# A DLRM tower with two CIN layers: slab 1's pair products are built from fields read back from HBM, gathers and weight loads are reordered, and TensorE adds two slots of the last tile

### Which function is being tuned?

```python
e = stack([tbl_f[ids[:, f]] for f in range(32)], axis=1)       # (1024, 32 fields, 32 dims)
x0 = e; prev = e; outs = []
for W in (filter_0, filter_1):                                 # (32*32, 128), (32*128, 128)
    z = einsum('bhd,bmd->bhmd', x0, prev).reshape(b, h * m, d)
    prev = relu(einsum('bpd,pn->bnd', z, W[0])); outs.append(prev)
z = sum(concatenate(outs, axis=1), axis=-1)                    # (1024, 256)
h = concatenate([z, dense_ctx], axis=1)                        # (1024, 272)
y = relu(relu(h @ W_top1 + b_top1) @ W_top2 + b_top2) @ W_top3
```

### What does the change do?

`EARLY` goes from 2 to 1: slab 1's fields are written to HBM and read back, and its products are multiplied from windows, with an fp32r matmul for its last chunk. The first two gathers of slab 1 follow slab 0's at once; slab 2's four gathers and slab 3's first two are asked for at steps 0 to 8. SyncE loads the w0 folds first, and W1's first piece after the first half of slab 0 has been gathered; VectorE, not GpSimd, adds the w0 folds. The first two tiles are summed by GpSimd alone, without the accumulating DMA. DVE waits for each window by itself. On the last tile, TensorE adds the last product slot to its PSUM sum, where VectorE added it to `part`, and one early piece of the dense layer comes after that sum.

```diff
-EARLY = 2
+EARLY = 1
-GATHER_AT = [1, 3, 5, 7]
+GATHER_AT = [0, 2, 4, 6, 7, 8]
+FIRST_BY_DMA = 2
+def by_dma(tile):
+    return FIRST_BY_DMA <= tile < BY_DMA
 def additions(tile):
-    return products - HALF_SLOTS - 1 if tile < BY_DMA else products - 1
+    return products - HALF_SLOTS - 1 if by_dma(tile) else products - 1
 EARLY_LEAD = {
-    1: LEAD | {"x0": [27], "multiply": [27, 25, 23, 21, 19], "copy": [24, 22, 20, 18, 16],
-               "transpose": [22, 20, 18, 17, 15], "layer 1": [13, 12, 11, 10, 9], "finish": [7], "low": [6],
-               "sum": [-17], "pairs": [], "last high": [], "last low": []},
-    EARLY: LEAD | {"pairs": [42, 39, 36, 33, 29], "last high": [27], "last low": [25], ...
-    EARLY + 1: LEAD | {"pairs": [50, 46, 42, 38], ...
+    1: LEAD | NO_TURN | {"x0": [22], "pairs": [20, 18, 16, 14, 12], "last high": [10], "last low": [9],
+                         "layer 1": [16, 14, 12, 10, 7], "finish": [5], "low": [4], "sum": [-17]},
+    2: LEAD | NO_TURN | {"pairs": [38, 36, 34, 32, 29], "last high": [27], "last low": [25], "layer 1": [26, 23, 20, 18, 15]},
+    3: LEAD | NO_TURN | {"pairs": [50, 46, 42, 38]},
-WARM_UP = [40, 6]
+WARM_UP = [40, 4]
-W1_HIGH = [2, 4, 6]
+W1_HIGH = [0, 2, 6]
-W0_LAST_AT = 3
-W0_HIGH_AT, W0_LOW_AT = 8, 17
+W0_LAST_AT = 1
+W0_HIGH_AT, W0_LOW_AT = 4, 7
 def gathers_before(tile):
-    return min((EARLY + 1) * SLAB_GATHERS + PACE * min(tile, TILES) + max(tile - TILES, 0), GATHERS)
+    return min(2 * SLAB_GATHERS + len(GATHER_AT) + PACE * min(tile, TILES) + max(tile - TILES, 0), GATHERS)
 def has_last(n):
-    return n >= EARLY and (n - EARLY) % TWO == 0
+    return n == EARLY or n > EARLY and n % TWO == 0
             # SyncE (read_windows: one semaphore for the base, one for each window)
             sp.dma_start(ids_sb[:], ids_t).then_inc(ids_loaded, 16)
-            read_w1(0)
             sp.dma_start(folds[:], folds_in).then_inc(fold_loaded, 16)
             sp.dma_start(tails[:], tails_in).then_inc(fold_loaded, 16)
             sp.wait_ge(gathered_half[0], 16 * HALF_GATHERS)
-            read_w1(1)
+            read_w1(0)
             sp.wait_ge(gathered_half[1], 16 * HALF_GATHERS)
-            for i in range(2, W1_PIECES):
+            for i in range(1, W1_PIECES):
                 read_w1(i)
             # GpSimd, after slab 0's gathers
-            pool.wait_ge(fold_loaded, 16 * 2)
-            nc.gpsimd.tensor_tensor(w0[:, 0:FULL, :], folds[:, 0, :, :], folds[:, 1, :, :], ALU.add).then_inc(w0_ready, 1)
-            ... (slab 1's gathers, each after a wait: multiplied 5, multiplied 10, transposed 10, layer1_done 2)
+            for i in range(2):
+                gather(SLAB_GATHERS + i)
+            pool.wait_ge(multiplied, CHUNKS + 1)
+            for i in range(2, SLAB_GATHERS):
+                gather(SLAB_GATHERS + i)
             for tile in range(BY_DMA):
-                add_slots(tile)
-                if tile > 0:
+                if by_dma(tile):
+                    add_slots(tile)
+                else:
+                    add_up(tile)      # add_product for each addition, then the two folds
+                if tile > FIRST_BY_DMA:
                     add_rest(tile - 1)
             # VectorE
 def multiply_pairs(n, i):
                 if i == 0:
-                    dve.wait_ge(window_loaded[n], 16 * (FULL + 1))
+                    dve.wait_ge(base_loaded[n % 2], 16 * ((n - EARLY) // 2 + 1))
                 if i < FULL:
+                    dve.wait_ge(window_loaded[n % 2][i], 16 * ((n - EARLY) // 2 + 1))
 def fold_last():
-                dve.wait_ge(prods_done, prods_before(ALL_TILES))
                 dve.wait_ge(last_added, 1)
-                nc.vector.tensor_tensor(added, added, prod[:, LAST_TILE % PROD_TILES, last, :], ALU.add).then_inc(last_added, 1)
-                dve.wait_ge(last_added, 2)
             # VectorE, ahead of layer 2: the w0 adds first, low_w1(0) and low_w1(1) behind turn_half(1)
-            for k in range(W1_LOW[0]):
-                low_w1(k)
-            turn_half(0)
             dve.wait_ge(fold_loaded, 16 * 2)
+            nc.vector.tensor_tensor(w0[:, 0:FULL, :], folds[:, 0, :, :], folds[:, 1, :, :], ALU.add).then_inc(w0_ready, 1)
             nc.vector.tensor_tensor(w0_tail[:], tails[:, 0, :], tails[:, 1, :], ALU.add).then_inc(w0_ready, 1)
+            turn_half(0)
             copy_half(0)
             turn_half(1)
+            for k in range(W1_LOW[0]):
+                low_w1(k)
             # TensorE
 def sum_last_tile():
+                pe.wait_ge(prods_done, prods_before(ALL_TILES))
+                for i in (last, 0):       # before: slot 0 alone
+                    for u in range(GROUP):
+                        ... matmul(total, ident, slot i, group u) ...
-                begin_mlp1(range(begun[1], begun[2]))
                 pe.wait_ge(last_folded, 2)
                 ... matmul(total, ident, cur2) ...
             sum_last_tile()
+            begin_mlp1(range(begun[1], begun[2]))
             sum_layer2(GROUPS - 1)
```

More of the change, by code:

```diff
@@ L105 @@
 }
+NO_TURN = {"multiply": [], "copy": [], "transpose": []}
 EARLY_LEAD = {
-    1: LEAD | {"x0": [27], "multiply": [27, 25, 23, 21, 19], "copy": [24, 22, 20, 18, 16],
-               "transpose": [22, 20, 18, 17, 15], "layer 1": [13, 12, 11, 10, 9], "finish": [7], "low": [6],
-               "sum": [-17], "pairs": [], "last high": [], "last low": []},
-    EARLY: LEAD | {"pairs": [42, 39, 36, 33, 29], "last high": [27], "last low": [25],
-                   "multiply": [], "copy": [], "transpose": []},
-    EARLY + 1: LEAD | {"pairs": [50, 46, 42, 38], "multiply": [], "copy": [], "transpose": []},
+    1: LEAD | NO_TURN | {"x0": [22], "pairs": [20, 18, 16, 14, 12], "last high": [10], "last low": [9],
+                         "layer 1": [16, 14, 12, 10, 7], "finish": [5], "low": [4], "sum": [-17]},
+    2: LEAD | NO_TURN | {"pairs": [38, 36, 34, 32, 29], "last high": [27], "last low": [25], "layer 1": [26, 23, 20, 18, 15]},
+    3: LEAD | NO_TURN | {"pairs": [50, 46, 42, 38]},
 }
-LATER_LEAD = LEAD | {"multiply": [], "copy": [], "transpose": []}
+LATER_LEAD = LEAD | NO_TURN
 FIRST_SUM_AT = 9
@@ L325, in build_program @@
         scratch_written = [sem(f"scratch_written{n}") for n in range(SLABS)]
-        window_loaded = [sem(f"window_loaded{n}") for n in range(SLABS)]
+        base_loaded = [sem(f"base_loaded{i}") for i in range(2)]
+        window_loaded = [[sem(f"window_loaded{i}_{t}") for t in range(FULL)] for i in range(2)]
         last_loaded = [sem(f"last_loaded{n}") for n in range(SLABS)]
@@ L456, in read_windows @@
                 sp.dma_start(base[:, n % 2, :],
-                             fields(n, 0, [row, FIELDS], [0, SHIFTS])).then_inc(window_loaded[n], 16)
+                             fields(n, 0, [row, FIELDS], [0, SHIFTS])).then_inc(base_loaded[n % 2], 16)
                 for t in range(FULL):
                     sp.dma_start(window[:, n % 2, t, :],
-                                 fields(n, SHIFTS * t, [row, FIELDS], [row, SHIFTS])).then_inc(window_loaded[n], 16)
+                                 fields(n, SHIFTS * t, [row, FIELDS], [row, SHIFTS])).then_inc(window_loaded[n % 2][t], 16)
             def read_last(n):
-                two = [0 if n + 1 == SLABS else slab, TWO]
-                if n + 1 < SLABS:
+                two = [0 if n == EARLY else slab, TWO]
+                if n > EARLY:
                     sp.wait_ge(scratch_written[n + 1], 16 * 2)
@@ L550, in add_rest @@
                 total = part[:, tile % 2, :]
-                pool.wait_ge(slots_added[tile % 2], 16 * (tile // 2 + 1))
+                pool.wait_ge(slots_added[tile % 2], 16 * ((tile - FIRST_BY_DMA) // 2 + 1))
                 wait(pool, folds_done, 2 * (tile - 2) + 1)
@@ L557, in add_rest, with add_up @@
                     nc.gpsimd.tensor_tensor(total, total, more, ALU.add).then_inc(sums_done, 1)
+                for i in range(2):
+                    fold(tile, i)
+            def add_up(tile):
+                for i in range(additions(tile)):
+                    add_product(tile, i)
                 for i in range(2):
@@ L582, in _ @@
                 gather(g)
-            pool.wait_ge(fold_loaded, 16 * 2)
-            nc.gpsimd.tensor_tensor(w0[:, 0:FULL, :], folds[:, 0, :, :], folds[:, 1, :, :], ALU.add).then_inc(w0_ready, 1)
[L585 to L592, removed]
+            for i in range(2):
+                gather(SLAB_GATHERS + i)
+            pool.wait_ge(multiplied, CHUNKS + 1)
+            for i in range(2, SLAB_GATHERS):
+                gather(SLAB_GATHERS + i)
             for i, step in enumerate(GATHER_AT):
                 pool.wait_ge(mix_done, step + 1)
-                gather(EARLY * SLAB_GATHERS + i)
+                gather(2 * SLAB_GATHERS + i)
             for tile in range(BY_DMA):
-                add_slots(tile)
-                if tile > 0:
+                if by_dma(tile):
[3 more added lines that the diff above has]
```

(29 more changed lines are left out.)

### What did one profiled run look like?

How to read it: one execution, slowest core, us unless ns; L and a number is a source line. 1 busy time by engine, 2 the same in 40 slices (tenths; PEclk the granted TensorE clock), 3 DMA queues, 4 the chain that set the end, 5 groups by cost and what they waited for, 6 DMA issues and landing times.

```text
span 243.8 us, 3867 instructions; the slowest of 8 cores (240.0 to 243.8 us)
## 1 busy us (share of the span) xinstructions
PE 235.1 (96%) x1010; PEld 180.8 (74%) x1010; DVE 189.4 (78%) x589; ACT 176.4 (72%) x611; POOL 167.1 (69%) x177
## 2 busy tenths in 40 slices
PE   7799999999997999999999999999999999999976
PEld 7577765767785778877787778877887788888865
DVE  0778984899399996988597979889978658689931
ACT  2369973786797668985899579966997589886511
POOL 5647547589968989578998982947666755777800
PEclk9999999999999999999999999999999999999977
DMA  5591359479596455995586568964444444544000
GB/s 85 177 236 14 67 106 253 88 132 272 108 248 144 91 101 120 187 306 129 108 210 184 94 130 159 210 152 86 89 86 87 86 86 79 97 86 87 3 0 0
DMA packets 13672, 30.36 MB, mean 125 GB/s; under 512 B 2273, under 2 KB 4354, under 8 KB 13650
## 3 DMA queue, kind: packets, MB, share of 16 engines
q0 software_dynamic: 5344, 16.26, 35.8%
q1 hardware_dynamic: 8306, 13.86, 21.2%
HBM read 13.59 MB, written 0.79 MB: 59 GB/s over the span
## 4 chain that ended last, share of the span: by engine, by line
PE 82%; DVE 10%; DMA 2%; issue 2%; ACT 2%; SPq 0%; DVEq 0%
PE mix L991 22%; PE mix L992 21%; PE mix L993 21%; PE layer_ps L970 8%; DVE prod L805 5%; DMA prod<-in_w 2%; PE layer_ps L962 2%; DVE pairs L754 1%; PE mix L1073 1%; ACT prod L629 1%; PE mix L1035 1%; DVE turning L743 1%; PE mix L942 1%; PE sums_ps L952 1%; PE layer_ps L952 1%
## 5 line engine op out<-in xcount | busy, mean ns | idle before, releaser
L629 ACT ACTIVATE prod<-mix,x 128x128 f32<-128x128 f32 x420 | 116.5, 387 | 31.2 <-PE mix L993 30.0
L991 PE MATMUL mix<-w_hi,cur_hi 128*128 128x512 f32 x256 | 113.1, 442 | 1.6 <-DVE prod L805 1.4
L805 DVE SCALAR_TENSOR_TENSOR prod<-mix,x,prod 128x128 f32<-128x128 f32 x348 | 95.2, 342 | 23.3 <-ACT prod L629 16.9
L993 PE MATMUL mix<-w_hi,cur_lo 128*128 128x512 f32 x256 | 100.2, 391 | 0.0
L992 PE MATMUL mix<-w_lo,cur_hi 128*128 128x512 f32 x256 | 100.1, 391 | 0.0
L991 PEld LDWEIGHTS mix<-w_hi,cur_hi 128*128 128x128 f32 x256 | 48.1, 188 | 20.0 <-issue 6.4
L992 PEld LDWEIGHTS mix<-w_lo,cur_hi 128*128 128x128 f32 x256 | 48.1, 188 | 15.3 <-issue 6.7
L993 PEld LDWEIGHTS mix<-w_hi,cur_lo 128*128 128x128 f32 x256 | 48.0, 188 | 10.5
L544 POOL DMA_DIRECT2D prod<-prod x30 | 28.2, 940 | 35.4 <-DVE prod L805 23.6
L553 POOL TENSOR_TENSOR part<-prod 128x512 f32<-128x512 f32 x30 | 47.9, 1596 | 5.6 <-DMA prod<-prod 5.5
L629 ACT ACTIVATE prod<-mix,x_twice 128x128 f32<-128x128 f32 x144 | 40.0, 405 | 11.0 <-PE mix L993 10.5
(11 more groups left out here) (81 smaller groups left out, 133.9 us busy)
## 6 DMA issues: line engine op xcount, KB each, us to landing
prod<-prod POOLq DMA_DIRECT2D x30, 512.0 KB, 5.1
window<-fields_scratch SPq DMA_DIRECT2D x24, 256.0 KB, 6.2
prod<-in_w SPq DMA_DIRECT2D x4, 512.0 KB, 6.0
base<-fields_scratch SPq DMA_DIRECT2D x6, 256.0 KB, 3.4
top<-in_top SPq DMA_DIRECT2D x2, 512.0 KB, 8.6
fields_scratch<-land SPq DMA_DIRECT2D x12, 64.0 KB
base_last<-fields_scratch SPq DMA_DIRECT2D x9, 64.0 KB, 3.4
window_last<-fields_scratch SPq DMA_DIRECT2D x9, 64.0 KB, 3.1
```

Source lines behind the costliest of these rows:

```text
L629: op = nc.scalar.activation(prod[:, tile % PROD_TILES, i, cols], mix[(n * STEPS + s) % MIX_BANKS][:, cols], ACT.Copy, scale=scale_of(n, j, h))
L805: nc.vector.scalar_tensor_tensor(so_far, mix[(n * STEPS + s) % MIX_BANKS][:, cols], scale_of(n, j, h), so_far, ALU.mult, ALU.add).then_inc ...
L991: nc.tensor.matmul(bank[:], hi, w1_hi[:, cols], start=True, stop=False)
L993: nc.tensor.matmul(bank[:], lo, w1_hi[:, cols], start=False, stop=True).then_inc(mix_done, 1)
```

### How fast was the old version?

| what | value |
|---|---|
| time, median of 3 executions | 245.84 us (245.66 to 246.66) |
| profiled execution: own time, span of its slowest core | 245.87 us, 243.8 us |
| PE busy in the span (slowest core) | 235.1 us, 96% |
| DVE, ACT, POOL busy | 189.4, 176.4, 167.1 us (78, 72, 69%) |
| chain that ended last | PE 82%, DVE 10%, DMA 2%, issue 2%, ACT 2% |
| first layer 2 matmul | 18.19 us |
| span and mean granted clock, core 1 | 240.0 us, 1.000 |
| the same, core 0 | 242.3 us, 0.993 |
| the same, core 6 | 243.8 us, 0.986 |
| the 16 matmuls of the second dense layer (L1073), core 1 and core 6 | 2.02 us, 3.62 us |
| granted clock of core 6 from 234.5 to 238 us and from 238 to 241 us | 0.50, 0.50 |

### Faster or slower?

The edit saved 0.57% of the run time.

The change is faster by half a per cent: 244.43 us (median of 20, 243.37 to 245.85) against 246.02 us (median of 20) before, measured beside it. The ratio is 0.9943, 95% interval 0.9927 to 0.9959. The profiled execution took 245.01 us; its slowest core spans 243.1 us (243.8 us before). Some executions, of the kernel before as well, ran at a lower granted clock on some cores and took 247.4 to 273.4 us; the ratios here leave them out.

A forecast was written before the change was run, and what follows sets the result against it. TensorE was taken to bound the kernel, busy 235.1 of 243.8 us. The terms 2.3 + 0.5 + 0.3 - 1.0 + 0.6 + 2.6 gave 5.3 us saved: 240.5 us, range 237.5 to 244.0.

The forecast's parts named there:

- The work removed: TensorE's order: slab 1's transposes leave it, with the waits for VectorE's products, counted as 2.3 us since some ends overlap.
- the last chunk: Slab 1's last chunk on TensorE: two fp32 matmuls (1.1 us) become one fp32r, saving about 0.5 us.
- the four 16-row transposes: Slab 1's 16-row transposes on TensorE: about 0.3 us removed, taken at the same rate as the full ones.
- New stalls, counted as 1 us net: TensorE waiting because slab 1's fields come by HBM behind W1, and slab 2's reads queue behind them: 1 us lost.
- whether slab 1's fields would land in time: Slab 1's fields, needed by step 12, about 27 us; should take less than slab 2's 16 us from write to product.
- The front, counted as 0.3 us sooner: Start of the kernel: may begin 0.3 us sooner, since the folds no longer queue behind W1.
- The end, counted as 0.6 us: Kernel's end: VectorE's 1.51 us add leaves the chain, TensorE's added matmuls and GpSimd's last sum take half: 0.6 us saved.
- the clock, counted as 2.6: Dense layers at the end: filling the 1.08 us gap stops the clock's fall on most cores, up to 3.4 us, counted 2.6.

### Why was the prediction wrong?

The prediction said 240.5 us, 5.3 us less than before; the change measured 244.43 us, 1.6 us less. It had the direction right, and the mechanism at the end of the kernel; the stalls of layer 2 and the start it had wrong.

**Main cause of the measured outcome.** The whole gain is the end's. With the end alone changed, the kernel took 243.37 us (ratio 0.9904); with everything but the end it took 247.48 us (ratio 1.0071), slower than before; both together give 0.9943. Slab 1 by way of HBM, with the new order of the front, takes about 3.3 us of work out of TensorE's layer 2 and then makes it stand for about 4.5 us that it did not stand before.

**The work removed: right in kind, somewhat too small.** The prediction counted 2.8 us, 2.3 for the transposes with the waits for them and 0.5 for the last chunk. On core 6 all of TensorE's waits in layer 2 come to 1.90 us before (0.48 for the transposes' inputs, 1.42 in a wait for VectorE near 77 us that stands in both kernels) and 5.90 us after (1.38 of them near 77 us). Without them layer 2 took 208.3 us before (210.23 less 1.90) and 205.1 us after (210.96 less 5.90): 3.3 us of work, and the old 0.5 us of waits besides. One term of the sum was read too low: for the four 16-row transposes 0.3 us was counted, and they took 0.6 us in the trace before.

**New stalls, counted as 1 us net: the step that failed.** Besides the wait near 77 us, which stands in both kernels, TensorE stood 4.5 us in layer 2 on core 6, 4.8 us on core 1 and 3.85 to 5.3 us over the eight cores, where it had stood 0.3 to 0.7 us before; and on cores 0, 1 and 5 the clock fell behind the longest wait (0.51 in the mean from 45.5 to 49 us on core 1, which is 1.7 us lost). The prediction asked whether slab 1's fields would land in time. They mostly did: 10.5 us from write to product, where slab 2's had taken 16. What it did not ask is where VectorE's new work stands in VectorE's fixed order against TensorE's. The split of slab 1's last chunk into high and low parts stood at step 23 of slab 0's 32, behind that step's multiply-adds, and TensorE wanted its result at step 25: 1.2 to 2.1 us of standing on every core, while VectorE had idled 0.7 to 1.1 us just before. With the split moved one step sooner that wait was gone and the kernel took 242.83 us (ratio 0.989). So at least that part was order, and not load or transfers. Some of it did come back: 0.4 to 0.8 us at slab 1's start, and on some cores up to 1.5 us near 70 us.

**The front, counted as 0.3 us sooner: wrong.** The first layer 2 matmul starts at 18.22 us in the mean, 18.07 before. The first half of slab 0's rows does land sooner, at 7.0 to 8.3 us (8.6 to 9.2 before), but W1's first piece, asked for at that moment, then delays the second half, to 12.46 us on core 1, and W1 itself is late for layer 2 (up to 2.1 us of waits for its low parts). On core 1, the slowest, TensorE stood 1.3 us at 11.2 us and the clock was at 0.50 for 3.4 us behind it, another 1.7 us lost. With that piece asked for first again, the second half had landed by 9.9 us on every core and those waits were gone, though the first layer 2 matmul still started at 18.15 us in the mean, since the first half now landed later; the kernel took 243.48 us (ratio 0.9916), a gain over the whole change that its interval doesn't prove, while the mean span of the eight cores fell from 241.2 to 240.1 us. The Trainium skill's "DMA: Bandwidth & Descriptors", under "Queues, rings and completion order", says that each DMA engine takes turns among the queues that have work for it, packet by packet. That agrees with 512 KB of W1 on SP's queue holding up gathers on GpSimd's.

**The end, counted as 0.6 us, and the clock, counted as 2.6: right in kind, too large.** From the last layer 2 matmul to the last ScalarE instruction it was 10.5 to 13.5 us, and is 9.8 to 9.9 us on all cores. The two cores whose clock had held before (10.5 us) show the 0.7 us of the shorter order; the rest, 1.5 to 3.0 us, is the clock, which no longer falls now that the gap of 1.08 us ahead of the last column sum is filled. Measured with nothing else changed, the two together are 2.4 us, not 3.2. In that kernel the clock held through the end on all eight cores; with the end undone in the changed kernel, the gap was back and the clock fell there on four of the eight.

**The two repairs together** (the split one step sooner, W1's first piece asked for first) gave a ratio of 0.9834 on three executions (241.37 to 244.14 us): by that ratio 4.1 us of the 5.3 that were predicted, and about 1.7 us more than the end alone. The mean span of the eight cores was 237.1 to 238.3 us, against 239.5 to 240.0 us with the end alone. So slab 1 by way of HBM does pay once its new waits are mended, though part of what is seen here is the wait of 1.4 us near 77 us, which was missing on three of the cores. The 0.9 to 3.2 us that TensorE waits for slab 1's first product remained (1.0 to 2.2 us); what causes it is open, and whether a later place for that matmul pays was not tried.

### What carries over to other kernels?

When work moves from a saturated engine to a slack one, check its place in the slack engine's order at the step where the other needs it; spare time just before it was worth nothing here, because the order put the new work behind it. A gap in TensorE could cost twice here, once as a gap and, on some of the cores, again as a stretch at half clock (1.7 us or more), and the slowest core decides. Split a bundle of edits into its independent ends and time each: here one of them was worth 2.4 us and the rest cost 1.7.

### What did the runs show of the hardware?

- TensorE stood 2.1 us at slab 1's last chunk on six cores: behind that the clock went from 1.00 (2.4 GHz) to 0.50 (1.2 GHz) on three of them and held on three. It held too on the two cores that stood 1.2 and 1.6 us. At the end of the kernel before, gaps of 0.34 to 0.44 and 1.08 us, close together, stood on all eight cores and brought the fall on six. The Trainium skill's "TensorE: Matmul & The Clock Gate", under "What's actually happening", calls the throttled state the default and activity what releases it. Both levels are seen here, and the clock came back to 1.00 under steady matmuls after each fall but those in the last microseconds of a kernel.
- VectorE's split with both inputs in SBUF took 1.53 us while GpSimd was adding from SBUF (core 0) and 0.68 us when it was not (core 4). The 256-column fold at the end took 1.20 us beside GpSimd's add and 0.43 us after it, and a 128x512 pair product near 75 us took 2.44 us beside such an add and 0.68 us ahead of it. The Trainium skill's "SBUF — State Buffer", under "Who interferes with whom", says that such a VectorE instruction contends with a GpSimd one that reads SBUF; the trace agrees.
- Between 10 and 12 us of the changed kernel ScalarE and VectorE both stood on several cores and went on together at 12.0 to 12.2 us (cores 1, 2 and 3), though on core 3 TensorE's transposes had ended at 10.6 us. Core 3, ScalarE and VectorE:

```profile
12.08 0.90 ACT L653 ACTIVATE pairs<-mix 128x256 f32<-128x256 f32 x3 [10.04 <-PE mix L949]
...
12.12 0.76 DVE L757 COPY pairs<-mix 128x256 f32<-128x256 f32 x2 [2.13 <-remote]
```

  It cost TensorE 2.0 us there. No run settles what held them.
